# Residual additions on TensorE, another order for the last attention position, and one scale step less in a decoder layer

## The edit

Four of the eight residual pairs change hands: positions 2 and 3 of the attention's residual, and batch entries 0 and 1 of the scan's. TensorE adds them into `p_x` as products with the identity matrix, and ScalarE copies the sum to SBUF and takes the row sums in the same instruction. The last position's attention is placed one or two units earlier on GpSimd, VectorE and TensorE, with two of the three weight clips after its query-key products. In the feed-forward part the quotient that takes a third step on VectorE (maximum to scale, reciprocal, times the up-scale) is rewritten so that the second step gives it.

```diff
 # TensorE: out_proj(l)
-                                       start=(e == 0), stop=(e == 1))
+                                       start=(e == 0), stop=(e == 1 and l < 2))
+                    if l >= 2:
+                        mm = pe.matmul(p_x[:, tt * E:(tt + 1) * E], ident[:], x_sb[:, 2 * l + tt, :], start=False, stop=True)
...
+            def turn_y_add(p):
+                for tt in range(2):
+                    for h in range(HALF):
+                        pe.matmul(p_x[:, tt * E + h * P:tt * E + (h + 1) * P], y[:, h, p * S + tt * P:p * S + (tt + 1) * P],
+                                  ident[:], start=True, stop=False)
+                        mm = pe.matmul(p_x[:, tt * E + h * P:tt * E + (h + 1) * P], ident[:],
+                                       x1[:, 2 * p + tt, h * P:(h + 1) * P], start=False, stop=True)
                 mm.then_inc(s_yt, 1)
...
-                if j >= 4:
+                if j >= 4 and j != DS + 3:
                     sum_state(j - 3)
...
                 if j == 19:
                     out_proj(2)
+                    sum_state(DS)
                 if j == 20:
                     pe.wait_ge(s_yz, 1)
-                    pe.wait_ge(s_res1, 3)
-                    turn_y(0, p_x)
+                    pe.wait_ge(s_tsum, 2)
+                    turn_y_add(0)
                 if j == 21:
-                    pe.wait_ge(s_x2, 1)
-                    turn_y(1, p_x)
+                    pe.wait_ge(s_tsum, 4)
+                    turn_y_add(1)
...
+                if j == 25:
+                    pe.wait_ge(s_tsum, 6)
+                    turn_o(3, (0,))
                 if j == 26:
-                    pe.wait_ge(s_x2, 2)
-                    turn_o(3, (0,))
+                    turn_o(3, (1,))
                 if j == 27:
-                    turn_o(3, (1,))
-                if j == 28:
                     out_proj(3)
...
 # ScalarE: stats(a, p, n), and its places
-                for t in range(2 * p, 2 * p + 2):
-                    act.activation(junk[:, t % 2, :], a[:, t, :], ACT.Copy, accum_out=tsum[:, t:t + 1]).then_inc(s_tsum, 1)
+                for t in range(2 * p, 2 * p + 2):
+                    act.activation(a[:, t, :], p_x[:, (t % 2) * E:(t % 2 + 1) * E], ACT.Copy,
+                                   accum_out=tsum[:, t:t + 1]).then_inc(s_tsum, 1)
...
-                if i in (16, 17, 18):
-                    weight_round(i - 16)
+                if i in (16, 17, 19):
+                    weight_round((16, 17, 19).index(i))
...
+                if i == 20:
+                    act.wait_ge(s_oproj, 3)
+                    stats(x1, 2, 1)
                 if i == 21:
-                    act.wait_ge(s_res1, 3)
-                    stats(x1, 2, 1)
+                    act.wait_ge(s_yt, 1)
+                    stats(x2, 0, 2)
                 if i == 22:
-                    act.wait_ge(s_x2, 1)
-                    stats(x2, 0, 2)
+                    probs(3)
+                    act.wait_ge(s_yt, 2)
+                    stats(x2, 1, 3)
                     standardise1(2)
-                if i == 23:
-                    act.wait_ge(s_x2, 2)
-                    stats(x2, 1, 3)
-                    probs(3)
...
                 if i == 28:
-                    o_out(3)
                     rounded(0)
                     rounded(1)
-                if i == 30:
-                    act.wait_ge(s_res1, 4)
+                    act.wait_ge(s_oproj, 4)
                     stats(x1, 3, 4)
...
 # GpSimd
+            def up_scales(g):
+                some = slice(4 * g, 4 * g + 4)
+                pool.wait_ge(s_inv, g + 1)
+                pool.tensor_tensor(dscale[:, some], iscale[:, some], qeps[:].to_broadcast([P, 4]), ALU.mult)
+                pool.tensor_tensor(uwscale[:, some], uscale[:, some], wscale[:, 2:3].to_broadcast([P, 4]),
+                                   ALU.mult).then_inc(s_dscale, 1)
...
-                if i in (15, 16, 17):
-                    weight_clip(i - 15)
-                if i == 18:
-                    pool.wait_ge(s_qkp_sb, 4)
+                if i in (15, 19, 21):
+                    weight_clip((15, 19, 21).index(i))
+                if i == 16:
+                    pool.wait_ge(s_qkp_sb, 3)
                     pool.wait_ge(s_ot, 2)
                     query_keys(3, 0, 2, 0)
-                if i == 19:
+                if i == 17:
+                    query_keys(3, 2, 1, 2)
+                if i == 18:
                     pool.wait_ge(s_ot, 3)
-                    query_keys(3, 2, 2, 2)
+                    query_keys(3, 3, 1, 3)
                 if i == 20:
                     root_act(1, 4, 2, nmr, s_nmr1)
-                if i == 21:
                     centre(3)
                 if i == 22:
                     root_act(3, 0, 4, nmr2, s_nmr)
+                    shares(3)
+                    pool.wait_ge(s_qkp_sb, 4)
+                    weighted(flat(vslot[3], 2), 3, 0, 2)
                 if i == 23:
-                    shares(3)
-                    weighted(flat(VSLOT[3], 2), 3, 0, 2)
-                if i == 24:
-                    weighted(flat(VSLOT[3] + 2, 2), 3, 2, 2).then_inc(s_pv, 1)
+                    weighted(flat(vslot[3] + 2, 2), 3, 2, 2).then_inc(s_pv, 1)
...
 # VectorE
                 if i == 19:
-                    residual1(2)
-                if i in (20, 21):
-                    residual2(i - 20, p_x)
+                    score(4, 3, 0, 2, 0)
                 if i == 20:
-                    score(4, 3, 0, 2, 0)
-                if i == 21:
-                    score(5, 3, 2, 2, 2)
+                    score(6, 3, 2, 2, 2)
+                    dve.wait_ge(s_qkr, 5)
                     highest(5, 3)
...
-                if i == 28:
-                    residual1(3)
+                    dve.reciprocal(iscale[:, 0:4], uscale[:, 0:4]).then_inc(s_inv, 1)
...
-                dve.tensor_scalar(hs[:, t:t + 1], hmax[:, t % 2:t % 2 + 1], uscale127[:, t:t + 1], Q_EPS, ALU.mult,
+                dve.tensor_scalar(hs[:, t:t + 1], hmax[:, t % 2:t % 2 + 1], 1.0 / 127.0, dscale[:, t:t + 1], ALU.mult,
                                   ALU.add).then_inc(s_hs, 1)
...
-                dve.reciprocal(hi[:, t % 2:t % 2 + 1], hs[:, t:t + 1]).then_inc(s_hi, 1)
-
-            def up_inverse(t):
-
-                dve.wait_ge(s_hi, t + 1)
-                dve.tensor_tensor(hr[:, t % 2:t % 2 + 1], uscale[:, t:t + 1], hi[:, t % 2:t % 2 + 1],
-                                  ALU.mult).then_inc(s_hr, 1)
+                dve.reciprocal(hr[:, t % 2:t % 2 + 1], hs[:, t:t + 1]).then_inc(s_hr, 1)
```

More of the change, by code:

```diff
@@ L35 @@
 CSLOTS = 3
-VSLOT = (0, 0, 2, 0)
 def build(nc, xt, x, wqkv, wo, ctxt, inp, par, xproj, dtproj, wgate, wup, wdown, out):
@@ L109, in build @@
         uscale = sb("uscale", [P, NT])
-        uscale127 = sb("uscale127", [P, NT])
+        iscale = sb("iscale", [P, NT])
+        dscale = sb("dscale", [P, NT])
+        uwscale = sb("uwscale", [P, NT])
         hmax = sb("hmax", [P, 2])
@@ L117, in build @@
         nmr2 = sb("nmr2", [P, NT])
-        hi = sb("hi", [P, 2])
         hr = sb("hr", [P, 2])
         oscale = sb("oscale", [P, NT])
+        vslot = (0, 0, 3, 0)
         conv = delta
@@ L172, in build @@
             sem, ["s_gm", "s_um", "s_gate", "s_hid", "s_ffn", "s_hs", "s_hi", "s_hr", "s_qf", "s_hq", "s_hqtp", "s_hqt"])
-        s_hq_dve, s_split, s_tsum, s_nmean, s_ssq, s_qk_mm, s_qk_sb = map(
-            sem, ["s_hq_dve", "s_split", "s_tsum", "s_nmean", "s_ssq", "s_qk_mm", "s_qk_sb"])
+        s_inv, s_dscale, s_hq_dve, s_split, s_tsum, s_nmean, s_ssq, s_qk_mm, s_qk_sb = map(
+            sem, ["s_inv", "s_dscale", "s_hq_dve", "s_split", "s_tsum", "s_nmean", "s_ssq", "s_qk_mm", "s_qk_sb"])
         s_down, s_os, s_res3, s_bn, s_rstd3, s_fin, s_fin_dve = map(
@@ L341, in turn_o @@
                             mm = pe.matmul(p_x[:, e * 2 * P + tt * P:e * 2 * P + (tt + 1) * P],
-                                           prod[:, VSLOT[l] + m, tt * E + e * P:tt * E + (e + 1) * P], ident[:],
+                                           prod[:, vslot[l] + m, tt * E + e * P:tt * E + (e + 1) * P], ident[:],
                                            start=(m == 0), stop=(m == l))
@@ L360, in turn_y @@
                                           y[:, h, p * S + half * P:p * S + (half + 1) * P], ident[:])
+                mm.then_inc(s_yt, 1)
+            def turn_y_add(p):
[5 more added lines that the diff above has]
+                                       x1[:, 2 * p + tt, h * P:(h + 1) * P], start=False, stop=True)
                 mm.then_inc(s_yt, 1)
@@ L455, in _ @@
                     out_proj(2)
+                    sum_state(DS)
                 if j == 20:
                     pe.wait_ge(s_yz, 1)
-                    pe.wait_ge(s_res1, 3)
-                    turn_y(0, p_x)
+                    pe.wait_ge(s_tsum, 2)
+                    turn_y_add(0)
                 if j == 21:
```

(116 more changed lines are left out.)

## What the kernel has to compute

```python
# x: (4, 256, 256), ctx: (4, 256, 128); T = 1024 tokens, E = 256
# 1. attention over the FIRST axis (4 positions, causal), 16 heads of 16
qkv = einsum('lne,fe->lnf', x, weight_qkv)
attn = softmax(where(causal, einsum('lnhd,mnhd->nhlm', q * SCALE, k), -inf))
x = layernorm(x + einsum('lne,fe->lnf', attn @ v, weight_out))
# 2. selective scan over ctx, gated by silu(x): 256 channels, 16 states, 256 steps
u = silu(conv(in_proj_w @ ctx) + conv_b);  delta = softplus(dt_proj_w @ dt_lo + b)
state = state * exp(delta * A) + delta * u * B_t;  y_t = state @ C_t
x = layernorm(x + (y + D * u) * silu(x))
# 3. quantised feed-forward, I = 1024: weights to {-1, 0, 1}, activations to int8
def qlinear(x, w):
    s = max(abs(x), -1) / 127 + 1e-5
    return (clip(round(x / s)) @ quantised(w)) * s * w_scale
x = layernorm(x + qlinear(silu(qlinear(x, w_gate)) * qlinear(x, w_up), w_down))
```

## The kernel as it stood

| | |
|---|---|
| median of 3 runs | 199.59 us (198.27 to 199.71) |
| profiled execution, its span | 200.5 us, 198.5 us |
| VectorE busy | 177.5 us (89%) |
| TensorE matmul busy | 159.1 us (80%) |
| ScalarE busy | 149.4 us (75%) |
| GpSimd busy | 135.7 us (68%) |
| mean granted TensorE clock | 0.947 |
| last scan ends | at 150.4 us |

### Its profile

How to read it: one execution, slowest core, us unless ns; L and a number is a source line. 1 busy time by engine, 2 the same in 40 slices (tenths; PEclk the granted TensorE clock), 3 DMA queues, 4 the chain that set the end, 5 groups by cost and what they waited for, 6 DMA issues and landing times.

```text
span 198.5 us, 2042 instructions
## 1 busy us (share of the span) xinstructions
PE 159.1 (80%) x600; PEld 83.6 (42%) x600; DVE 177.5 (89%) x208; ACT 149.4 (75%) x228; POOL 135.7 (68%) x130
## 2 busy tenths in 40 slices
PE   7876899999999659969695696489999855979480
PEld 7222345443356324435462141186544432544460
DVE  1598989989999999989999999969999889799983
ACT  6598998469999514999999298663987389788660
POOL 7000069756799689998999999994787255088833
PEclk9999999999999979999999699969999995799979
DMA  5999263221111311211111232121100000001012
GB/s 145 340 434 423 104 200 107 56 104 54 55 59 53 99 60 48 63 53 53 53 53 64 64 83 58 54 88 68 54 0 2 0 0 0 3 0 53 26 53 79
DMA packets 7977, 16.70 MB, mean 84 GB/s; under 512 B 1016, under 2 KB 2304, under 8 KB 7456
## 3 DMA queue, kind: packets, MB, share of 16 engines
q1 hardware_dynamic: 7968, 16.59, 24.7%
HBM read 15.47 MB, written 1.11 MB: 84 GB/s over the span
## 4 chain that ended last, share of the span: by engine, by line
PE 27%; DVE 25%; POOL 24%; issue 12%; ACT 11%; POOLq 0%; DVEq 0%; ACTq 0%
POOL cs L931 12%; PE p_y L321 10%; DVE state L1125 7%; DVE cs L1268 3%; POOL wraw L938 3%; PE p_g L341 3%; ACT decay L645 3%; DVE p_b L1117 3%; DVE hmax L1273 2%; POOL prod L908 2%; DVE delta L1093 2%; POOL prod L914 2%; PE p_b L240 2%; PE p_g L376 2%; PE p_y L251 1%
## 5 line engine op out<-in xcount | busy, mean ns | idle before, releaser
L931 POOL TENSOR_TENSOR cs<-state,c_ring 128x1024 f32<-128x1024 f32 (+1 forms) x32 | 74.7, 2338 | 35.7 <-DMA c_ring<-bc_dram 21.8
L1125 DVE TENSOR_TENSOR_SCAN state<-decay,p_b 128x1024 f32<-128x1024 f32 x32 | 72.8, 2279 | 1.0 <-ACT decay L645 0.9
L321 PE MATMUL p_y<-cs,ident 128*128 128x512 f32 x128 | 62.8, 617 | 1.6 <-DVE y L1176 1.6
L645 ACT ACTIVATE decay<-delta,a_neg 128x510 f32<-128x510 f32 x64 | 42.3, 709 | 4.9 <-DVE state L1125 4.8
L1117 DVE TENSOR_TENSOR p_b<-du,p_g 128x1024 f32<-128x1024 f32 x32 | 39.1, 1223 | 4.7 <-PE p_g L302 3.4
L321 PEld LDWEIGHTS p_y<-cs,ident 128*128 128x128 f32 x128 | 25.1, 198 | 22.4 <-issue 18.0
L302 PE MATMUL p_g<-bc,sel 96*128 96x512 bf16 x32 | 12.6, 393 | 11.4 <-DVE p_b L1117 10.4
L828 ACT ACTIVATE state<-cs,magic,hr 128x1024 f32<-128x1024 f32 (+1 forms) x9 | 10.1, 1140 | 4.8 <-DVE hr L1287 4.8
L341 PE MATMUL p_g<-ident,prod 128*128 128x128 f32 x72 | 10.7, 310 | 3.2 <-POOL prod L914 2.3
L1037 POOL TENSOR_SCALAR wraw<-state 128x1024 bf16<-128x1024 f32 x7 | 7.3, 1043 | 8.5 <-ACT state L828 8.5
L341 PEld LDWEIGHTS p_g<-ident,prod 128*128 128x128 f32 x72 | 10.1, 220 | 6.6 <-issue 4.0
(11 more groups left out here) (178 smaller groups left out, 277.7 us busy)
## 6 DMA issues: line engine op xcount, KB each, us to landing
c_ring<-bc_dram SPq DMA_DIRECT2D x32, 256.0 KB, 3.1
xt_sb<-xt SPq DMA_DIRECT2D x2, 512.0 KB, 6.8
x_sb<-x SPq DMA_DIRECT2D x1, 1024.0 KB, 8.4
wraw<-wgate SPq DMA_DIRECT2D x1, 1024.0 KB, 10.5
wraw<-wup SPq DMA_DIRECT2D x1, 1024.0 KB, 12.4
wraw<-wdown SPq DMA_DIRECT2D x1, 1024.0 KB, 14.4
out<-decay SPq DMA_DIRECT2D x8, 128.0 KB, 1.9
wqkv_sb<-wqkv SPq DMA_DIRECT2D x1, 768.0 KB, 5.9
```

Of the source, the lines that this page charges most:

```text
L321: mm = pe.matmul(p_y[:, cols(h)], ident[:], cs[:, i % CSLOTS, cols(h)], start=(n == 0), stop=(n == DS - 1))
L645: ins = act.activation(decay[:, k, h, :, 1:S], delta[:, h, cols(c)].rearrange("p (b s) -> p b s", b=2)[:, :, 1:S], ACT.Exp, scale=a_neg[:, ...
L931: pool.tensor_tensor(cs[:, k, 0:n * BANK].rearrange("p (h t) -> p h t", h=n), state[:, b, 0:n * BANK].rearrange("p (h t) -> p h t", h=n), ...
L1125: dve.tensor_tensor_scan(state[:, i % STATES, :], decay[:, i % 2].rearrange("p h b s -> p (h b s)"), inj(i), 0.0, ALU.mult, ALU.add).then_ ...
```

## Expected

Two engines were taken as full where the change acts, GpSimd the stricter, with VectorE as busy. 199.6 + 0.3 (scan stage) - 1.7 (feed-forward tail) = 198.2 us, range 196.2 to 200.4.

## Measured

Run time went up by 3.6%.

The changed kernel takes 207.01 us (median of 4 runs, 206.73 to 207.54) against 199.65 us (4 runs, 198.27 to 200.54): the ratio is 1.036, 95% interval 1.031 to 1.041. The forecast was 198.2 us.

The account below looks back on a forecast made before the run.

Parts of the forecast that it names:

- GpSimd's work stays; the weighted values come at about 127.1 us: Last attention position on GpSimd: only order changes, so its weighted values come one state product, 2.3 us, earlier than 129.5 us.
- Unit 27's injection comes near 131 us, so VectorE stands where it stood or 1 us behind; scan stage +0.3 us: End of scan stage: transposes precede unit 27's broadcast, ending near 130.7 us; injection moves from 128.4 to near 131 us.
- VectorE loses 2.5 us there, and TensorE's additions fit: Late scan stage: VectorE drops one wait and three additions, 2.5 us; TensorE's last output projection gains about 0.9 us.
- The tail gains 6 x 0.28 = 1.7 us: Feed-forward tail: the third scale step leaves the chain on the six tiles that VectorE bounds, saving 1.7 us.
- The strongest way to the other side: TensorE's delays add 2.4 us of stalls, tail returns only 0.5 us: 201.5 us; slower by over 1% got 0.10.

## Afterwards

### Why the prediction was wrong

The main cause of the slowdown, 207.0 us against 199.65 us, is that TensorE runs its list in order and was given two pieces of side work ahead of what the scan needed, each before its input was there. Both orders together made 1.036 of a ratio that is 0.981 without them: the early transposes 3.2%, the order at unit 19 2.3%, against 1.9% that the rest of the change gains. The residuals on TensorE alone gave a ratio of 0.990; how the rest of that gain divides between GpSimd's order and the scale step was not tried.

The larger loss, 5.9 us by the medians and 3.2 to 3.5% by the ratios, is the transposes of the last attention position, placed one unit earlier on TensorE. GpSimd has their input ready at 131.1 us; TensorE stands before them from 126.9 us, 4.4 us idle, with the broadcast of row 27 behind them. VectorE waits 3.96 us for it, then 0.84 and 0.98 us for the two that follow. With the transposes, projection and copy put back one unit and nothing else, the kernel took 201.1 us, ratio 1.001; with unit 19 in order as well it took 197.6 us, ratio 0.981, against 203.5 us without the move.

The second loss, 2.0 to 2.3% by the ratios (0.981 against 1.001, 1.013 against 1.036), is the order at unit 19. By the medians it is 3.5 us, but between rounds in which the kernel before took 199.7 and 200.65 us. ScalarE copies the transposed values only after a weight output of 1.99 us and a weight rounding of 2.08 us; TensorE waits 3.69 us for the copy. The sum of state 16, put behind the projection, no longer fills that time: it frees GpSimd's buffer so late that GpSimd idles 2.9 us, and together with the projection it holds row 21, for which VectorE waits 4.23 us. Putting back the sum alone gave 203.7 us, the copy ahead of the rounding alone 203.4 us, both 203.5 us.

Step by step:

- **"GpSimd's work stays; the weighted values come at about 127.1 us": wrong in the changed kernel, 131.1 us.** The step took GpSimd as never idle. It read the order of GpSimd's own list and not the buffer that TensorE's moved sum frees; GpSimd idled 2.9 us for it. With the order at unit 19 put back they came at 127.4 us, and with the transposes later too at 126.4 us, as forecast. The move of the sum and of the rounding stood in the diff, and the forecast gave neither a term.
- **"Unit 27's injection comes near 131 us, so VectorE stands where it stood or 1 us behind; scan stage +0.3 us": the injection was right, the sum wrong.** With unit 19 in order, injection 27 came at 131.75 us, after transposes of 3.75 us (3.62 was assumed). But the stage from scan 16 to scan 31 still took 65.3 us against 62.9, so +2.3 us and not +0.3, and 5.4 us more than with the transposes late; in the changed kernel it took 68.7 us. The step compared injection 27 with where injection 28 had been and stopped there. Once TensorE is behind, every further piece stands before a broadcast: the second half of the transposes (another 0.49 us of VectorE's time) and the longer projection (0.98 us). The right comparison was with the same transposes one unit later, where TensorE had broadcast row 27 before it waited: there VectorE did not wait for rows 27 to 29 at all, and 0.43 us for row 30 behind the projection.
- **"VectorE loses 2.5 us there, and TensorE's additions fit": the first half right, the second only in part.** VectorE's busy time fell by 3.1 us in the whole kernel. The residuals moved alone made the kernel 198.6 us, ratio 0.990 (0.981 to 0.998), but with 3.3 us more of waits for broadcasts in the execution that was profiled.
- **"The tail gains 6 x 0.28 = 1.7 us": the size was wrong; nothing came of it here.** The third scale step stood on the chain at four tiles of the kernel before and not at six, with 0.10, 0.31, 0.34 and 0.17 us. From the end of the last scan to the end the changed kernel took 48.5 us against 48.1. Where VectorE bounds the tiles the period did fall: VectorE's products of gate and up follow each other from tile 4 to tile 7 at 3.60, 3.60 and 3.61 us, and before at 3.66, 3.86 and 3.86. So the 0.26 us came on two tiles, not on six. At tiles 3 and 4 the products wait for TensorE and ScalarE (0.60 and 0.88 us), and the way from the last scan to tile 4's product is 23.3 us against 23.2. At the end the last two projections down (L512, 8 and 16 records) took 1.34 + 3.62 us against 1.92 + 2.01 us before, at a granted clock of 0.50 in the last stretch, which cost another 1.0 us. In the six kernels with the new scale steps this part took 48.3 to 48.5 us where the last 16 records took 3.62 us, and 47.35 to 47.5 us where they took 1.9 to 2.3 us; the two with the old steps took 48.1 and 47.8 us. So at equal clock the gain is some 0.4 to 0.7 us.
- **The strongest way to the other side, "TensorE, blocked longer at the transposes and the longer projection, delays two broadcasts": right in mechanism, too small (2.4 us).** VectorE's waits there were 4.22 + 0.49 + 0.98 = 5.7 us with unit 19 in order, against 1.74 + 0.23 = 2.0 us in the kernel before: 3.7 us of new stalls. That kernel took 203.5 us against 200.65 us of the kernel before on the same chip. What took the changed kernel to 207.0 us, the order at unit 19, was on neither side of the forecast.

TensorE's clock made the blocks longer. These are four stretches of the changed kernel (the stretch, its length, the busy time of PE, PEld, DVE, ACT and POOL, and then the granted clock as a share of full speed):

```profile
101.00:107.10 6.10, 6.09 (x16) 4.16 (x17) 2.30 (x2) 2.87 (x10) 3.52 (x2) 0.72 0.22 83
107.10:115.00 7.90, 7.90 (x45) 5.83 (x44) 7.37 (x6) 5.03 (x15) 7.25 (x5) 1.00 0.10 33
126.90:131.20 4.30, 0.00 (x0) 0.00 (x0) 4.21 (x3) 4.04 (x5) 4.30 (x4) 0.81 0.14 40
131.20:137.50 6.30, 6.23 (x21) 4.91 (x22) 2.34 (x3) 2.00 (x5) 4.55 (x2) 0.59 0.24 80
```

And two of the kernel before, at unit 19 and at the transposes:

```profile
98.10:103.70 5.60, 5.54 (x18) 3.25 (x19) 5.12 (x6) 5.60 (x6) 5.43 (x4) 1.00 0.14 47
129.60:134.70 5.10, 5.05 (x21) 4.27 (x22) 3.36 (x4) 2.54 (x4) 4.58 (x2) 0.67 0.24 76
```

After 3.69 us idle the mean granted clock is 0.72, after 4.4 us idle 0.59, a mixture of 1.2 and 2.4 GHz, and in the busy stretch between them 1.00 (2.4 GHz). The same 16 transpose records took 3.75 us after the long idle (4.72 us, with unit 19 in order) and 2.02 us at full clock. The Trainium skill, TensorE: Matmul & The Clock Gate, Part 1 (What's actually happening), says that the throttled state is the default and activity releases it; the trace agrees with these numbers. Here the wait cost its own length and 1.7 us more of the transposes. The kernel before paid the second part too: 3.62 us for these records, after 2.3 us idle. New against that kernel is the lower clock at unit 19.

One long wait is not needed for it. With only the transposes put back one unit, TensorE idled 1.41, 1.41 and 0.61 us between short pieces of work; the four records of the next sum then took 3.68 us, against 1.88 us at full clock, and the clock of that stretch was 0.76:

```profile
129.00:136.00 7.00, 6.89 (x25) 4.06 (x26) 6.85 (x6) 5.06 (x10) 7.00 (x5) 0.76 0.25 77
```

### What to carry to other kernels

Where engines run lists in order, side work may be placed early on the engine that makes the input, but on the engine that uses it only behind whatever others need from that engine meanwhile: compare the time at which the input is ready with the time at which the engine reaches it. For every moved line, ask which semaphore it raises and who waits for that, a freed buffer too; with the sum moved TensorE idled 3.69 us in place of 1.6 us, and GpSimd 2.9 us in place of none. When one placement is priced, price it against the same work one slot later, and carry the delay through the slots that follow.

### What the runs showed that was not expected

- Two faults at one unit were one loss: with either of them cured, or both, the kernel took 203.7, 203.4 and 203.5 us, and 207.0 us with neither cured. Two faults six units apart added: 3.2 to 3.5% and 2.0 to 2.3%.
- One unit of TensorE's order was worth 5.9 us, against 3.4 us for a unit of the scan on VectorE. VectorE's waits for broadcasts, 7.9 us against 2.2 us, hold nearly all of it; behind them are TensorE's idle time before the transposes, 4.72 us in place of 0.92 us before the sum ahead of them, and 1.7 us for the clock.
- The change without its two orders and with the transposes where they were is faster than the kernel before, 197.6 us, ratio 0.981 (0.973 to 0.989). Why the clock stayed full in its last projections and fell in the changed kernel's was not tried; it stays open.
